# A conditional attention and expert block on one core: the loads, transposes and sums of the opening reordered

### Which function is being tuned?

```python
# x: (8, 256, 256); key = value = fside: (8, 256, 256); E = 8 experts, F = 1024
q = x + braak_embed[braak_stages][..., None]     # (8, 256, 1): one number per row s of a batch
attn = softmax(einsum('bsd,btd->bst', q, key))
x = x + einsum('bst,btd->bsd', attn, key)
# second layer, h = x
expert = einsum('be,ebsd->bsd', gating, einsum('ebsf,efd->ebsd', silu(h @ Wg) * (h @ Wu), Wd))
shared = (silu(h @ Sg) * (h @ Su)) @ Sd
x = x + (1 - sg) * expert + sg * shared
```

### What does the change do?

Eight changes of order, and none of the arithmetic:

- The biases of batches 2 to 7 are issued by SP behind the rows of their batch, where GpSimd issued them before; bias 0 goes ahead of the key rows of batch 1. The gate tables on GpSimd wait for the key rows of batch 3.
- TensorE transposes x and key one batch ahead, where it was two.
- The low parts of x, block pair 0, are made in two pieces: two tiles at the end of batch 5, the third at the end of batch 6, with the first sums before the maxima of batch 7.
- The attention products of batches 6 and 7 are cut in halves and put at two places of the first quad each.
- A Silu on one column is put right behind the last exponentials.
- The high parts of x, block pair 1, are made in slots 0 and 1, where it was slot 2.
- The sums of x, block pair 1, move from GpSimd to VectorE, to the start of slot 2, and the low parts ahead of `hidden(0)`.
- The residuals of batches 6 and 7 come one step later on VectorE.

```diff
--- before.py
+++ after.py
@@ -120,8 +120,7 @@
         ident_zeroed = sem("ident_zeroed")
         ident_ready = sem("ident_ready")
         stage_loaded = sem("stage_loaded")
-        first_bias_loaded = [sem(f"first_bias_loaded{i}") for i in range(2)]
-        bias_loaded = sem("bias_loaded")
+        bias_loaded = [sem(f"bias_loaded{i}") for i in range(B)]
         x_loaded = [sem(f"x_loaded{i}") for i in range(B)]
         k_loaded = [sem(f"k_loaded{i}") for i in range(B)]
         gates_loaded = sem("gates_loaded")
@@ -255,13 +254,17 @@
                     sp.dma_start(w_raw[:, 0:4:3, gu, :], w[:, :, (p + FP) * P:(p + FP + 1) * P]).then_inc(w_loaded, 16)
                 sp.dma_start(d_raw[:, :, :], d_src[:, p:FT:FP, :]).then_inc(w_loaded, 16)
 
-            for b in range(B):
+            load_rows(xn[0][:, :, :], x, 0, x_loaded[0])
+            load_rows(kn[0][:, :, :], key, 0, k_loaded[0])
+            load_rows(xn[1][:, :, :], x, 1, x_loaded[1])
+            sp.wait_ge(stage_loaded, 16)
+            load_bias(sp, 0).then_inc(bias_loaded[0], 16)
+            load_rows(kn[1][:, :, :], key, 1, k_loaded[1])
+            load_bias(sp, 1).then_inc(bias_loaded[1], 16)
+            for b in range(2, B):
                 load_rows(xn[b][:, :, :], x, b, x_loaded[b])
                 load_rows(kn[b][:, :, :], key, b, k_loaded[b])
-                if b == 1:
-                    sp.wait_ge(stage_loaded, 16)
-                    for i in range(2):
-                        load_bias(sp, i).then_inc(first_bias_loaded[i], 16)
+                load_bias(sp, b).then_inc(bias_loaded[b], 16)
 
             def load_expert(e):
                 def tiles(w):
@@ -332,16 +335,18 @@
                                             probs[b % 2][:, t, k * P:(k + 1) * P], ident[:, :])
                 last.then_inc(probsT_done, 1)
 
-            def attend(b):
-
-                pe.wait_ge(probsT_copied, b + 1)
-                if b:
-                    pe.wait_ge(x1_ready, b)
-                for d in range(DT):
+            def attend(b, ds=(0, 1)):
+
+                if 0 in ds:
+                    pe.wait_ge(probsT_copied, b + 1)
+                    if b:
+                        pe.wait_ge(x1_ready, b)
+                for d in ds:
                     for k in range(ST):
                         last = pe.matmul(attn_ps[:, d * S:(d + 1) * S], kn[b][:, k, d * P:(d + 1) * P],
                                          probsT[:, k, :], start=(k == 0), stop=(k == ST - 1))
-                last.then_inc(attn_done, 1)
+                if DT - 1 in ds:
+                    last.then_inc(attn_done, 1)
 
             def product(ps, left, right, p, m, gu, begin):
 
@@ -457,12 +462,10 @@
             transpose_xk(1)
             warm(2)
             scores(0)
-            transpose_xk(2)
             for b in range(1, B - 1):
                 scores(b)
                 transpose_probs(b - 1)
-                if b + 2 < B:
-                    transpose_xk(b + 2)
+                transpose_xk(b + 1)
                 attend(b - 1)
             scores(B - 1)
 
@@ -472,13 +475,16 @@
 
             def beside_first_g(k):
                 if k == 1:
-                    attend(B - 2)
+                    attend(B - 2, (0,))
                 if k == 3:
+                    attend(B - 2, (1,))
                     transpose_probs(B - 1)
 
             def beside_first_u(k):
                 if k == 1:
-                    attend(B - 1)
+                    attend(B - 1, (0,))
+                if k == 3:
+                    attend(B - 1, (1,))
 
             half(0, 0, 0, beside_first_g)
             half(0, 0, 1, beside_first_u)
@@ -528,6 +534,7 @@
 
             def x_high(m, rights):
 
+                act.wait_ge(x1_ready, (m + 1) * B // 2 if B11 not in rights or m else 2)
                 for r in rights:
                     act.copy(xb_hi[m][:, r, :], x_source(m, r)).then_inc(xhi_done, 1)
 
@@ -613,41 +620,38 @@
                 if p is not None:
                     w_sums_high(c, p)
                 if first and i == 2:
-                    x_high(1, (B11, B21, B22))
+                    x_sums_high(1, 0)
                 copy_q(t, 1)
-                if first and i == 2:
-                    x_sums_high(1, 0)
                 high(0, t)
-                copy_v(t, 1)
                 if first and i == 2:
                     x_sums_high(1, 1)
+                copy_v(t, 1)
+                if first and i < 2:
+                    x_high(1, ((B11, B21), (B22,))[i])
                 high(1, t)
                 high(2, t)
 
             copy_xk(0)
             copy_xk(1)
             exponentials(0)
-            copy_xk(2)
             for b in range(1, B - 1):
                 copy_probsT(b - 1)
-                if b + 2 < B:
-                    copy_xk(b + 2)
+                copy_xk(b + 1)
                 exponentials(b)
                 if b == 3:
                     w_high(0, 0, 0)
                     w_high(0, 0, 1)
                     w_sums_high(0, 0)
                 if b == 4:
-                    act.wait_ge(x1_ready, 2)
                     x_high(0, (B11, B21))
                 if b == 5:
-                    act.wait_ge(x1_ready, 4)
                     x_high(0, (B22,))
                 if b == 6:
                     x_sums_high(0, 0)
                     x_sums_high(0, 1)
             copy_probsT(B - 2)
             exponentials(B - 1)
+            act.activation(table_probe[:, :], ident[:, 0:1], ACT.Silu)
             copy_p1(0, 0)
             act.wait_ge(xblk_ready, 2)
             copy_q(0, 0)
@@ -683,10 +687,7 @@
         def _(dve):
             def queries(b):
                 dve.wait_ge(xT_copied, b + 1)
-                if b < 2:
-                    dve.wait_ge(first_bias_loaded[b], 16)
-                else:
-                    dve.wait_ge(bias_loaded, 16 * (B - 2))
+                dve.wait_ge(bias_loaded[b], 16)
                 dve.tensor_tensor(qT[b % 2][:, :, :], acc[:, :, cols(b)],
                                   bias[:, b:b + 1, :].broadcast_to([P, DT, S]), ALU.add).then_inc(q_ready, 1)
 
@@ -710,10 +711,10 @@
                 dve.tensor_tensor(acc[:, :, cols(b)], attn_ps[:, :].rearrange("p (d s) -> p d s", d=DT),
                                   acc[:, :, cols(b)], ALU.add).then_inc(x1_ready, 1)
 
-            def x_low(m):
-
-                dve.wait_ge(xhi_done, 5 * m + 3)
-                for r in (B11, B21, B22):
+            def x_low(m, rights, done):
+
+                dve.wait_ge(xhi_done, 5 * m + done)
+                for r in rights:
                     dve.tensor_tensor(xb_lo[m][:, r, :], x_source(m, r), xb_hi[m][:, r, :].bitcast(F32), ALU.subtract)
 
             def x_sums_low(m, part):
@@ -771,6 +772,9 @@
                 c, p = prep_of(e, i, last)
                 first = isinstance(e, int) and e == 0
                 last_hidden(t - 1)
+                if first and i == 2:
+                    dve.wait_ge(w_ready, FP)
+                    x_sums(dve, 1)
                 if i == FP:
                     take(e * PAIRS * 2 + 2, 1, e)
                 if i == 0 and not first:
@@ -781,11 +785,12 @@
                     take(e * PAIRS * 2 + i // FP * 2 + 1, i // FP * 2, e)
                 if p is not None:
                     w_low(dve, c, p)
+                if first and i == 2:
+                    x_low(1, (B11, B21, B22), 3)
                 hidden(0, t, pa[:, :], p2_done, t * 2 + 2)
                 if p is not None:
                     w_sums_low(dve, c, p)
                 if first and i == 2:
-                    x_low(1)
                     x_sums_low(1, 0)
                 sum_22(t, 1, u_sum[0])
                 hidden(1, t, u_sum[0], c22_done, t * 2 + 2)
@@ -802,17 +807,19 @@
                 queries(b + 1)
                 normalise(b)
                 residual(b - 1)
-            x_low(0)
+                if b == 5:
+                    x_low(0, (B11, B21), 2)
+            x_low(0, (B22,), 3)
+            x_sums_low(0, 0)
             maxima(B - 1)
-            x_sums_low(0, 0)
             x_sums_low(0, 1)
             normalise(B - 1)
+            sum_22(0, 0, g_tile(1))
             residual(B - 2)
-            sum_22(0, 0, g_tile(1))
             sum_21(0, 0, g_tile(3))
-            residual(B - 1)
             hidden(0, 0, pa[:, :], p2_done, 2)
             sum_22(0, 1, u_sum[0])
+            residual(B - 1)
             hidden(1, 0, u_sum[0], c22_done, 2)
             hidden(2, 0, pb[:, :], p3_done, 2)
             dve.wait_ge(coef_ready, 2)
@@ -836,9 +843,7 @@
             pool.affine_select(out=ident[:, :], in_=ident[:, :], compare_op=ALU.not_equal, fill=1.0, base=0,
                                pattern=[[-1, P]], channel_multiplier=1).then_inc(ident_ready, 1)
 
-            pool.wait_ge(stage_loaded, 16)
-            for b in range(2, B):
-                load_bias(pool, b).then_inc(bias_loaded, 16)
+            pool.wait_ge(k_loaded[3], 16)
```

(3 more changed lines are left out.)

### What did one profiled run look like?

The page is one execution under the profiler, slowest core; times in us unless marked ns, Lnnn a source line. Parts: engine busy times, 40 slices in busy tenths (PEclk is TensorE's granted clock), DMA queues, the critical chain, the costliest instruction groups (busy, mean ns, idle before and its releaser), DMA issues.

```text
span 1148.3 us, 15842 instructions
## 1 busy us (share of the span) xinstructions
PE 1131.4 (99%) x5028; PEld 934.2 (81%) x5028; DVE 613.5 (53%) x888; ACT 701.4 (61%) x1193; POOL 539.3 (47%) x463
## 2 busy tenths in 40 slices
PE   8899999999999999999999999999999999999998
PEld 7777788888888888888888888888888888888886
DVE  3755555554664556445545565455455555466434
ACT  4566576656665667566655666566656665666554
POOL 3566354535453445345534544354435453545333
PEclk9999999999999999999999999999999999999999
DMA  7010010101010010001000100010100010001001
GB/s 212 29 55 1 28 29 28 56 1 29 28 55 0 12 43 27 27 0 55 27 27 0 55 27 27 0 32 22 55 0 27 27 55 0 27 28 28 1 19 56
DMA packets 56158, 36.05 MB, mean 31 GB/s; under 512 B 3442, under 2 KB 55922, under 8 KB 56130
## 3 DMA queue, kind: packets, MB, share of 16 engines
q1 hardware_dynamic: 55776, 34.88, 10.3%
q0 software_dynamic: 352, 0.82, 0.4%
q10 hardware_dynamic: 2, 0.00, 0.0%
HBM read 33.59 MB, written 2.10 MB: 31 GB/s over the span
## 4 chain that ended last, share of the span: by engine, by line
PE 96%; DVE 1%; DMA 1%; ACT 1%; issue 1%; SPq 0%; ACTq 0%; DVEq 0%
PE bank L349 59%; PE bank L370 34%; PE bank L342 1%; DMA kn<-in_fside_BxSxS 1%; PE bank L323 1%; DVE xb_lo L717 0%; SPq L249 0%; DVE acc L763 0%; PE bank L331 0%; PE bank L415 0%; DVE probs L704 0%; PE bank L313 0%; DVE xb_lo L723 0%; DVE gate L750 0%; PE bank L305 0%
## 5 line engine op out<-in xcount | busy, mean ns | idle before, releaser
L858 POOL TENSOR_TENSOR h_lo<-gate,h_hi 128x512 fp32r<-128x512 f32 x288 | 408.9, 1441 | 559.2 <-ACT h_hi L586 559.2
L349 PE MATMUL bank<-xb_lo,uw_hi 128*128 128x512 f32 x1008 | 394.0, 391 | 6.3 <-ACT sums L574 1.9
L349 PE MATMUL bank<-xb_hi,uw_lo 128*128 128x512 f32 x1008 | 392.7, 390 | 0.0
L349 PE MATMUL bank<-xb_hi,uw_hi 128*128 128x512 f32 x1008 | 392.6, 389 | 0.0
L586 ACT CAST h_hi<-gate 128x512 fp32r<-128x512 f32 x288 | 178.4, 622 | 238.0 <-DVE gate L750 235.3
L349 PEld LDWEIGHTS bank<-xb_lo,uw_hi 128*128 128x128 f32 x1008 | 189.3, 188 | 49.5 <-issue 2.6
L370 PE MATMUL bank<-h_hi,dw_hi 128*128 128x512 f32 x576 | 224.5, 390 | 0.0
L370 PE MATMUL bank<-h_hi,dw_lo 128*128 128x512 f32 x576 | 224.1, 389 | 0.0
L349 PEld LDWEIGHTS bank<-xb_hi,uw_lo 128*128 128x128 f32 x1008 | 189.3, 188 | 39.5
L349 PEld LDWEIGHTS bank<-xb_hi,uw_hi 128*128 128x128 f32 x1008 | 189.4, 188 | 38.8
L370 PE MATMUL bank<-h_lo,dw_hi 128*128 128x512 f32 x576 | 177.3, 389 | 0.0
(11 more groups left out here) (74 smaller groups left out, 746.7 us busy)
## 6 DMA issues: line engine op xcount, KB each, us to landing
w_raw<-in_L_cond_Wg SPq DMA_DIRECT2D x64, 128.0 KB, 2.2
w_raw<-in_L_cond_Wu SPq DMA_DIRECT2D x64, 128.0 KB, 2.4
d_raw<-in_L_cond_Wd SPq DMA_DIRECT2D x32, 256.0 KB, 3.1
xn<-in_x SPq DMA_DIRECT2D x8, 256.0 KB, 7.7
kn<-in_fside_BxSxS SPq DMA_DIRECT2D x8, 256.0 KB, 8.3
w_raw<-in_L_cond_Sg SPq DMA_DIRECT2D x8, 128.0 KB, 2.3
w_raw<-in_L_cond_Su SPq DMA_DIRECT2D x8, 128.0 KB, 2.5
d_raw<-in_L_cond_Sd SPq DMA_DIRECT2D x4, 256.0 KB, 3.2
```

Source lines behind the costliest of these rows:

```text
L349: last = pe.matmul(ps[:, :], w[p][:, left, gu, :], a[m][:, right, :], start=(begin and k == 0), stop=(k == 2), skip_group_check=True)
L858: pool.tensor_tensor(h_lo[tile][:, :], g_tile(tile), h_hi[tile][:, :].bitcast(F32), ALU.subtract).then_inc(lo_done, 1)
```

### What were the times without the change?

| | before |
|---|---|
| median of three runs | 1149.08 us |
| the profiled execution, its own time | 1150.01 us |
| span of that execution | 1148.3 us |
| PE busy | 1131.4 us (99%) |
| ScalarE (ACT) busy | 701.4 us (61%) |
| VectorE (DVE) busy | 613.5 us (53%) |
| GpSimd (POOL) busy | 539.3 us (47%) |
| DMA moved | 36.05 MB |

### What was predicted before the run?

TensorE, busy 99% of the span, was taken as the bound, so only idle and slowed time could be won: 2 + 3.2 + 1.6 + 1.7 = 8.5 us, less 1, gives 1149.1 - 7.5 = 1141.6 us, range 1138.5 to 1145.5.

### What happened to the run time?

The kernel needs nearly the same time, 0.37% less.

The changed kernel takes 1144.75 us, the median of seven runs (1144.61 to 1145.51). Seven runs of the kernel before, beside it, give 1148.58 us (1147.57 to 1150.3). The measured ratio is 0.9963, with a 95% interval of 0.9948 to 0.9979 (it is not formed from these two medians, whose quotient is 0.9967): faster by 3.8 us, where 7.5 us were forecast.

A forecast was written before the change was run, and what follows sets the result against it.

The forecast's parts named there:

- The opening: Loads in order of use and one-ahead transposes run batches some 4 us sooner; ScalarE's wait for weights leaves 2 us.
- The pause ahead of the first quad: Making the low parts of x in two pieces shrinks TensorE's 1.9 us wait to some 0.4 us: 1.5 us.
- Clock and waits for v in the first quad: First quad: granted clock holds instead of falling to 0.66, 1.7 us; half attention products cover the waits for v, 1.6 us.
- Quad 4: At quad 4's entry, the 1.9 us wait for VectorE's sum goes as low parts fall into idle time: 1.7 us.
- flat microsecond: 1 us taken off the summed gains for operations of VectorE and GpSimd slowing each other.
- The way to a slower time: Waits for weights and extra VectorE work idle TensorE 4 us, clock halves, slot 2 sums cost 2 us: about 1152 us; slower 0.04.

### Why the direction was right and the size about twice too large

**Main cause of the measured 3.8 us.** The change takes pauses of TensorE away or shortens them at three places, and with them the fall of its clock that follows such a pause in some executions. Ahead of the first quad the pause shrinks from 1.9 to 0.7 us, in the first quad two waits of 1.9 us together become one of 1.1, and ahead of quad 4 a wait of 1.9 us becomes one of 0.6. The places were priced by putting each back alone, in ten runs each: the first quad (low parts of x in one piece, whole attention products) 1.9 us, the sums and parts of the second half of x at quad 4 1.6 us, the loads and the lookahead of the opening 1.05 us. By the measured ratios, which compare on the same chip, it is 2.2, 1.6 and 2.0 us. No single place carries it, and with uncertainties of 1 to 1.5 us each (the ratios 0.9982, 0.9977 and 0.9980 stand against 0.9963 with intervals of 0.001 to 0.0016 to either side) their order isn't settled.

Most of the gain needs no fall of the clock. Of 67 executions of the kernel before, on three chips, 14 have a mean granted clock of 1.000; their spans go from 1144.8 to 1146.9 us, with a median of 1145.8. The changed kernel's five with 1.000 have a median of 1142.9. That is 2.9 us at equal clock, and the rest of the 3.8, about 0.9 us, is an estimate of what the falls cost. (A mean shown as 1.000 can hide up to 0.6 us on either side.)

**The clock.** Before the change a pause of 1.9 us ahead of the first quad was followed by a granted clock of 0.66 over five microseconds; the changed kernel has a pause of 0.7 us and 1.00. With the first quad's order put back the pause was 2.5 us and the clock again 0.66. The forecast had this right. What it missed is that the fall does not come every time: behind the same pause of 1.9 us at quad 4 the clock stayed at 1.00 in one execution of the kernel before and was 0.56 to 0.59 in one with that part put back. The Trainium skill, page "TensorE: Matmul & The Clock Gate", section "What's actually happening", says that a gate passes only a share of the clock's pulses depending on how busy the engine has been recently, and that the moment of the switch varies from run to run; a fall in one of two executions fits that. The runs of the kernel before show what that does to a time: of 27 executions on one chip, the four with a mean granted clock of 1.000 had spans of 1145.2 to 1146.9 us, the thirteen with 0.995 to 0.997 had 1147.9 to 1151.6 us. The changed kernel's seven spans lie within 0.9 us.

**The opening: forecast 2 us, shown 1.2 to 3.9 in the traces and 1.05 in the median.** The step read: the batches run some 4 us sooner, and ScalarE's wait for the first weights takes 2 us back. The scores of batch 2 did start 3.7 us sooner, though 0.9 us of that is the transposes of one batch, still to be done. The step named a right brake and missed a second one. From the scores of batch 4 to those of batch 5 the lead fell from 3.7 to 2.65 us: PE waited 0.69 us behind ScalarE, and in other executions, where the first weights were ready at 25.4 to 25.9 us and not at 24.57, 1.4 to 2.0 us in one wait. At the next batch it fell to 2.07 us. There VectorE's normalise, 0.35 us long by itself, took 2.25 us: it started at 31.56 us in a GpSimd operation that ran from 30.86 to 33.67 us, and ended 0.14 us after it. The kernel before had this collision too (1.95 us), so only the difference between waits of 0.83 and 0.37 us is new. With that GpSimd operation cut in four, the normalise took 0.63 us and the first quad came 1.1 us sooner, 0.3 of which that execution had ahead of the edit. The Trainium skill, page "SBUF — State Buffer", section "SBUF: two separate sides", calls the port pair of the two engines "an exclusive lock, not a bandwidth split"; the traces agree. What the opening is worth hangs on when the rows of batch 3 land under the old loads. In two traces that differ from the changed kernel up to the first quad by the old loads and lookahead alone, that quad starts at 48.67 us where TensorE did not wait for these rows, and at 51.42 us where it waited 2.25 us for them and the granted clock fell to 0.81 and 0.85, against 47.49: 1.2 and 3.9 us. The median says 1.05.

**The pause ahead of the first quad: forecast 1.5 us, shown 0.2 to 0.8.** For its size this step was furthest off. The pause itself shrank by 1.2 us, from 1.9 to 0.7, but a part of it only moved. The two early pieces of the low parts hold VectorE ahead of the queries of batch 7, PE waits 0.76 us there, and from the scores of batch 6 to those of batch 7 it takes 6.02 us, where it took 5.06 in the kernel before and 5.10 with the low parts in one piece again. Counted from the scores of batch 6 to the first quad, one piece costs 10.83 us and two cost 9.99, a gain of 0.84 us. With the old opening kept, the same stretch went from 10.13 to 9.95 us, a gain of 0.18.

**Clock and waits for v in the first quad: forecast 1.7 + 1.6 = 3.3 us, shown 2.4.** From first to second quad it was 16.92 us before and 14.53 after. Without the early Silu it was 13.56 us, and 16.92 - 13.56 is 3.36 us: the forecast sum was right, and what went wrong is a step that it did not take. It passed over the Silu on one column, which puts a table load of 1.28 us between the last exponentials and the copy that TensorE waits for. That cost 0.97 us in the trace (median 1144.1 us without it, against 1144.75).

**Quad 4: forecast 1.7 us, shown 0.9 in the trace.** The low parts were said to fall into VectorE's idle time. They do, and the wait of 1.9 us for the sum is gone. But the sums of x that moved to VectorE run against GpSimd's low parts of the hidden products: two of the four take 1.78 us in place of 0.69, they end at 101.0 us, and PE waits 0.6 us for the sum behind them, in the quad ahead of quad 4, where the kernel before did not wait. In the median this place is worth 1.6 us. That the old pause also lets the clock fall in some executions would explain the rest; it is shown in one trace, where the first weights came 1.3 us late as well, and six of those ten executions have a mean clock of 1.000.

**The sum and the base.** Ahead of the first quad the terms gave 2 + 1.5 us and the traces 2.2, in it 3.3 and 2.4, at quad 4 1.7 and 0.9: the 8.5 us, 7.5 after the flat microsecond taken off for VectorE and GpSimd slowing each other, become 5.5, the difference of the traces. The rest is the base. The sum was read from one execution of 1150.01 us, whose own time is 1.4 us above the median of its kernel (1148.58), and taken off a median. The flat microsecond was about the right size: what is new in PE's waits behind such collisions is 0.5 us in the opening and 0.6 us ahead of quad 4.

**The way to a slower time** needed PE idle for 4 us more, a new fall of the clock and 2 us for the moved sums. The largest new wait was 1.1 us, the clock stayed up, and the sums cost 0.6 us.

**What stays open.** With the new order at the first quad alone, and the old loads, lookahead and quad 4, the trace was 3.4 us shorter than that of the kernel before, but the measured ratio of ten runs does not differ from 1 (0.9997, 0.9983 to 1.001), though the two medians lie 1.3 us apart (1148.19 and 1149.47 us). Three of the runs, near 1150.5 us, had a mean clock of 0.999, so that the clock does not explain them. No trace of one of those was taken. A late arrival of the rows, as in the traced execution with the opening put back, would do it, but that is argued and not shown.

### What carries over to other kernels?

Where the tensor engine is busy 99% of the time, look for its pauses of about 2 us and what the granted clock does behind them, and take the spread of the runs as a sign of such pauses: removing them narrows the spread as well as the median. Ahead of moving a stage forward, list for every engine what its next inputs are and when they land; 3.7 us won at the third batch were 1.1 us at the last, as the weights came no sooner and VectorE was given more to do. Compare such a lead between the same marks in both kernels, and look for a collision in the kernel before ahead of counting it as new. A table load belongs where its engine is not awaited, and one that another change has already covered should not be moved again.

### What did the runs show of the hardware that was not expected?

- A pause of 1.9 us of TensorE was followed by a granted clock of 1.00 in one execution and of 0.56 to 0.59 over the next 4 us in another, of nearly the same instructions around it.
- A VectorE scale of 128x256 fp32 in SBUF took 2.25 us instead of 0.35 beside one GpSimd operation of 1024 columns (2.81 us), and 0.63 us beside the same work in four operations of 256 columns, which together took 3.35 us; the stage behind came about 0.8 us sooner.
- The same first weights were ready for GpSimd at 24.57 to 25.89 us in kernels with the same loads.
